# Causal attention of a two-layer decoder: the weighting of the values as three fp32r products of split halves in place of one fp32 product

### Which function is being tuned?

```python
x = x + _L1_attn_ref(_layernorm(x), Wq, bq, Wkv, bkv, Wo)

def _L1_attn_ref(x, Wq, bq, Wkv, bkv, Wo):
    q = (x @ Wq + bq).reshape(Bsz, Tlen, NUM_HEADS, HEAD_DIM)
    kv = x @ Wkv + bkv
    k, v = (kv[..., :HEAD_DIM], kv[..., HEAD_DIM:])
    q = jnp.transpose(q, (0, 2, 1, 3)) + pe
    k = k + pe
    scores = jnp.einsum('bhqd,bkd->bhqk', q, k) * scale
    scores = jnp.where(causal, scores, jnp.finfo(scores.dtype).min)
    probs = jax.nn.softmax(scores, axis=-1)
    attn = jnp.einsum('bhqk,bkd->bhqd', probs, v)
    return jnp.transpose(attn, (0, 2, 1, 3)).reshape(Bsz, Tlen, NUM_HEADS * HEAD_DIM) @ Wo
```

### What does the change do?

The values and each turned chunk are held as a rounded half and the remainder (hi and lo, both fp32r). A chunk's weighting becomes hi*hi, lo*hi and hi*lo. ScalarE writes the hi half of all four turned chunks, VectorE the lo half, out of the same PSUM bank. The values are split once for each batch, in two pieces (ScalarE and VectorE) placed in F_ITEMS and in head 22.

```diff
@@ turned chunks, ScalarE
-            def d_turned(gh, k):
+            def d_turned_hi(gh, k):
                 hd = Head(gh)
                 act.wait_ge(t_mm, hd.c0 + k + 1)
                 act.wait_ge(v_mm, Head(gh - 1).c0 + k + 1)
                 lo = hd.chunk(k) * P
-                a.copy(pT[k][:, lo:S], bank[D_T[k % 2]][:, lo:S]).then_inc(pT_act, 1)
+                a.copy(pT_hi[k][:, lo:S], bank[D_T[k % 2]][:, lo:S]).then_inc(pT_hi_s, 1)
@@ order of ScalarE in one head
-                d_turned(gh, 0)
+                d_turned_hi(gh, 0)
+                d_turned_hi(gh, 1)
                 follow(do, start)
                 exp_scores(gh + 1, 0) if more else follow(do, D_FILL[0])
-                d_turned(gh, 2)
+                d_turned_hi(gh, 2)
                 exp_scores(gh + 1, 1) if more else follow(do, D_FILL[1])
+                d_turned_hi(gh, 3)
                 exp_scores(gh + 1, 2) if more else follow(do, D_FILL[2])
@@ turned chunks, VectorE
-            def d_turned(gh, k):
+            def d_turned_lo(gh, k):
                 hd = Head(gh)
-                dve.wait_ge(t_mm, hd.c0 + k + 1)
-                dve.wait_ge(v_mm, Head(gh - 1).c0 + k + 1)
+                dve.wait_ge(pT_hi_s, hd.c0 + k + 1)
                 lo = hd.chunk(k) * P
-                v.tensor_copy(pT[k][:, lo:S], bank[D_T[k % 2]][:, lo:S]).then_inc(pT_dve, 1)
+                v.tensor_tensor(pT_lo[k][:, lo:S], bank[D_T[k % 2]][:, lo:S], pT_hi[k][:, lo:S],
+                                ALU.subtract).then_inc(pT_lo_s, 1)
@@ order of VectorE in one head
-                d_turned(gh, 1)
+                d_turned_lo(gh, 0)
+                d_turned_lo(gh, 1)
                 if more:
                     max_scores(gh + 1, 0)
...
                     d_query(gh + 2)
+                d_turned_lo(gh, 2)
                 if more:
                     max_scores(gh + 1, 1)
-                d_turned(gh, 3)
+                d_turned_lo(gh, 3)
                 if more:
                     reciprocals(gh + 1, 1)
                     max_scores(gh + 1, 2)
@@ TensorE, d_turn
-                n = 2 * (gh - HEADS) + k // 2
-                if n:
-                    pe.wait_ge(pT_dve if k % 2 else pT_act, n)
+                if k >= 2 or gh > HEADS:
+                    pe.wait_ge(pT_lo_s, hd.c0 + k - 1)
@@ TensorE, d_weigh
-                pe.wait_ge(pT_dve if k % 2 else pT_act, 2 * (gh - HEADS) + k // 2 + 1)
-                mm(bank[D_U][:, c * P:S], values[hd.b][:, c, :], pT[k][:, c * P:S], k == 0,
-                   k == NT - 1).then_inc(v_mm, 1)
+                out, l_hi, l_lo = bank[D_U][:, c * P:S], val_hi[hd.b][:, c, :], val_lo[hd.b][:, c, :]
+                pe.wait_ge(pT_hi_s, hd.c0 + k + 1)
+                mm(out, l_hi, pT_hi[k][:, c * P:S], k == 0, False)
+                mm(out, l_lo, pT_hi[k][:, c * P:S], False, False)
+                pe.wait_ge(pT_lo_s, hd.c0 + k + 1)
+                mm(out, l_hi, pT_lo[k][:, c * P:S], False, k == NT - 1).then_inc(v_mm, 1)
@@ the values, ScalarE and VectorE (pieces "values" of F_ITEMS and of head 22)
+            def value_hi(b):
+                act.wait_ge(d_v_full, b + 1)
+                a.copy(val_hi[b][:], v_full[:]).then_inc(d_v_hi, 1)
+            def value_lo(b):
+                dve.wait_ge(d_v_hi, b + 1)
+                v.tensor_tensor(val_lo[b][:], v_full[:], val_hi[b][:], ALU.subtract).then_inc(d_v_ready, 1)
```

More of the change, by code:

```diff
@@ L98 @@
     ("chunk", 14), ("turnx", "D", 0), ("chunk", 15), ("split", "D", 0), ("chunk", 16), ("keys", "D", 0),
-    ("chunk", 17), ("queries", 16), ("chunk", 18), ("chunk", 19), ("queries", 17), ("chunk", 20), ("chunk", 21),
+    ("chunk", 17), ("values", 0), ("queries", 16), ("chunk", 18), ("chunk", 19), ("queries", 17), ("chunk", 20), ("chunk", 21),
     ("scores", 16, 0), ("chunk", 22), ("scores", 16, 1), ("chunk", 23), ("scores", 16, 2), ("scores", 16, 3)]
@@ L104 @@
     19: [[("turnx", "D", 1)], [], []], 20: [[("split", "D", 1)], [], []], 21: [[("keys", "D", 1)], [], []],
+    22: [[("values", 1)], [], []],
     24: [[("x_add", "D", 0)], late_d[0], late_d[1]], 25: late_d[2:5], 26: late_d[5:8], 27: late_d[8:11],
@@ L211, in build @@
                           for k, n in enumerate(("hi", "lo")))
-        values = [at(f"values{b}", [P, NT, P], VAL_AT + 2 * b * KB2) for b in range(B)]
+        val_hi, val_lo = ([at(f"val_{n}{b}", [P, NT, P], VAL_AT + (2 * b + k) * KB2, F32R) for b in range(B)]
+                          for k, n in enumerate(("hi", "lo")))
+        v_full = sb("v_full", [P, NT, P])
         w_hi, w_lo = ([sb(f"w_{n}{p}", [P, P], F32R) for p in range(2)] for n in ("hi", "lo"))
@@ L218, in build @@
                         for m, n in enumerate(("hi", "lo")))
-        pT = [at(f"pT{k}", [P, S], PT_AT + 2 * k * KB2) for k in range(NT)]
         uT = [sb(f"uT{p}", [P, S]) for p in range(2)]
@@ L287, in build @@
         tok_mm, tok_hi_s, tok_ready = sem("tok_mm"), sem("tok_hi"), sem("tok_ready")
-        k_hi_s, keys_ready, d_k_mm, d_k_full, d_v_mm, d_v_ready = (sem(n) for n in (
-            "k_hi", "keys_ready", "d_k_mm", "d_k_full", "d_v_mm", "d_v_ready"))
+        k_hi_s, keys_ready, d_k_mm, d_k_full, d_v_mm, d_v_full, d_v_hi, d_v_ready = (sem(n) for n in (
+            "k_hi", "keys_ready", "d_k_mm", "d_k_full", "d_v_mm", "d_v_full", "d_v_hi", "d_v_ready"))
         w_hi_s, w_ready, r_mm, q_first, q_hi_s, q_ready = (sem(n) for n in (
@@ L293, in build @@
             "s_mm", "max_ready", "exp_done", "denom_ready", "rdenom_ready", "probs_ready"))
-        t_mm, pT_hi_s, pT_lo_s, pT_act, pT_dve, v_mm, u_ready, o_mm = (sem(n) for n in (
-            "t_mm", "pT_hi", "pT_lo", "pT_act", "pT_dve", "v_mm", "u_ready", "o_mm"))
+        t_mm, pT_hi_s, pT_lo_s, v_mm, u_ready, o_mm = (sem(n) for n in (
+            "t_mm", "pT_hi", "pT_lo", "v_mm", "u_ready", "o_mm"))
         h_mm, h_gelu, y_mm = (sem(n) for n in ("h_mm", "h_gelu", "y_mm"))
@@ L689, in m_gates_piece @@
                 a.copy(gT[b][:], bank[LATE_BANK[b]][0:NE, :]).then_inc(m_gT, 1)
+            def value_hi(b):
+                act.wait_ge(d_v_full, b + 1)
+                a.copy(val_hi[b][:], v_full[:]).then_inc(d_v_hi, 1)
             do = {"turnx": turnx, "tokens": tokens, "F_gate": f_gate, "hidden": f_gelu, "chunk": lambda n: f_gelu(n + 2),
+                  "values": value_hi,
                   "E_q": e_q_piece, "E_exp": e_exp_piece, "E_t": e_t_piece,
@@ L872, in keys @@
                     dve.wait_ge(d_v_mm, b + 1)
-                    v.tensor_tensor(values[b][:], tiled(bank[V_BANK[b]]),
-                                    row("D_bv").unsqueeze(1).to_broadcast((P, NT, P)), ALU.add).then_inc(d_v_ready, 1)
+                    v.tensor_tensor(v_full[:], tiled(bank[V_BANK[b]]),
+                                    row("D_bv").unsqueeze(1).to_broadcast((P, NT, P)), ALU.add).then_inc(d_v_full, 1)
+            def value_lo(b):
+                dve.wait_ge(d_v_hi, b + 1)
+                v.tensor_tensor(val_lo[b][:], v_full[:], val_hi[b][:], ALU.subtract).then_inc(d_v_ready, 1)
             def tokens(b):
@@ L1067, in x_turned_lo @@
                                 ALU.subtract).then_inc(pT_lo_s, 1)
-            def d_turned(gh, k):
+            def d_turned_lo(gh, k):
                 hd = Head(gh)
-                dve.wait_ge(t_mm, hd.c0 + k + 1)
-                dve.wait_ge(v_mm, Head(gh - 1).c0 + k + 1)
+                dve.wait_ge(pT_hi_s, hd.c0 + k + 1)
                 lo = hd.chunk(k) * P
-                v.tensor_copy(pT[k][:, lo:S], bank[D_T[k % 2]][:, lo:S]).then_inc(pT_dve, 1)
+                v.tensor_tensor(pT_lo[k][:, lo:S], bank[D_T[k % 2]][:, lo:S], pT_hi[k][:, lo:S],
+                                ALU.subtract).then_inc(pT_lo_s, 1)
             do = {"stats": ln_stats_of, "hat": ln_hat_of, "split": split_z, "keys": keys, "tokens": tokens, "x_add": x_add,
+                  "values": value_lo,
                   "F_gate": f_gate, "F_split": f_split, "F_out": f_out, "E_s": e_s_piece,
@@ L1423, in scores @@
                     if n == NT * HEADS + 1:
-                        pe.wait_ge(d_v_ready, 1)
+                        pe.wait_ge(d_v_full, 1)
                     dst, n = bank[D_S[j % 2]], hd.keys(i)
```

### What does the profiler show before the change?

One profiled execution on the slowest core, in us unless ns is written; L12 is line 12 of the kernel. 1 busy time (PEld: TensorE's weight loads), 2 busy tenths in 40 slices (PEclk: granted clock), 3 DMA queues, 4 the chain that ended last, 5 costly groups with the idle time before them and its releaser, 6 DMA issues.

```text
span 551.6 us, 8992 instructions
## 1 busy us (share of the span) xinstructions
PE 498.1 (90%) x3156; PEld 420.6 (76%) x3156; DVE 313.3 (57%) x868; ACT 269.5 (49%) x576; POOL 192.2 (35%) x290
## 2 busy tenths in 40 slices
PE   4977788999999999998899999989888999889997
PEld 2875777887878778787787777767666788879996
DVE  5467667776777677833536766676783232541121
ACT  2124565556665656655335453535323546464442
POOL 3223333432343233531525776766643211000000
PEclk9997899999999999999999999999897999999999
DMA  8900000000000003001700000000000000000000
GB/s 234 277 1 1 0 2 0 2 1 1 1 1 2 1 3 85 0 1 42 199 1 2 19 21 6 14 20 21 19 1 0 1 2 2 0 1 20 1 1 20
DMA packets 17441, 14.17 MB, mean 26 GB/s; under 512 B 2899, under 2 KB 14325, under 8 KB 17397
## 3 DMA queue, kind: packets, MB, share of 16 engines
q1 hardware_dynamic: 17397, 13.60, 8.9%
HBM read 13.07 MB, written 0.52 MB: 25 GB/s over the span
## 4 chain that ended last, share of the span: by engine, by line
PE 58%; DVE 23%; issue 7%; POOL 5%; ACT 5%; DMA 1%; POOLq 0%; ACTq 0%; DVEq 0%
PE psum L1270 49%; DVE neg_max L1045 6%; PE psum L1440 5%; DVE pT_lo L1066 3%; POOL probs L485 3%; PE psum L1469 2%; DVE xhat L843 2%; ACT probs L742 2%; DVE rdenom L1060 1%; POOL rstd L439 1%; DVE bn L832 1%; PE psum L1284 1%; DVE denom L1056 1%; DVE q_full L1032 1%; ACT pT_hi L751 1%
## 5 line engine op out<-in xcount | busy, mean ns | idle before, releaser
L485 POOL TENSOR_SCALAR probs<-probs,rdenom 128x589 f32<-128x589 f32 (+4 forms) x128 | 82.7, 650 | 159.8 <-DVE rdenom L1060 158.2
L742 ACT ACTIVATE probs<-psum,neg_max 128x592 f32<-128x592 f32 (+4 forms) x128 | 82.2, 642 | 101.2 <-DVE neg_max L1045 100.9
L1045 DVE TENSOR_REDUCE neg_max<-psum 128x1 f32<-128x592 f32 (+4 forms) x128 | 80.0, 626 | 35.6 <-PE psum L1270 35.3
L1270 PE MATMUL psum<-k_hi,q_hi 128*128 128x296 f32 (+1 forms) x192 | 70.3, 366 | 4.5 <-ACT probs L742 4.0
L1270 PEld LDWEIGHTS psum<-M_w,h_full 128*128 128x128 f32 x512 | 66.7, 191 | 5.7
L646 ACT ACTIVATE h_full<-psum,M_b 128x512 f32<-128x512 f32 x64 | 43.9, 687 | 53.3 <-PE psum L1270 52.8
L1066 DVE TENSOR_TENSOR pT_lo<-psum,pT_hi 128x512 fp32r<-128x512 f32 (+1 forms) x80 | 53.1, 680 | 29.0 <-ACT pT_hi L751 28.8
L1270 PE MATMUL psum<-M_w,h_full 128*128 128x128 f32 x512 | 67.1, 274 | 0.0
L1270 PE MATMUL psum<-k_lo,q_hi 128*128 128x296 f32 (+1 forms) x192 | 59.9, 312 | 0.0
L1270 PE MATMUL psum<-k_hi,q_lo 128*128 128x296 f32 (+1 forms) x192 | 59.7, 311 | 0.0
L1270 PE MATMUL psum<-z_hi,w_hi 128*128 128x512 f32 x120 | 57.4, 478 | 1.9 <-DVE z_hi L851 1.5
(11 more groups left out here) (240 smaller groups left out, 916.9 us busy)
## 6 DMA issues: line engine op xcount, KB each, us to landing
M_w<-M_w_dram SPq DMA_DIRECT2D x8, 256.0 KB, 2.6
F_W1e<-F_W1e_dram SPq DMA_DIRECT2D x4, 256.0 KB, 3.0
F_W2e<-F_W2e_dram SPq DMA_DIRECT2D x4, 256.0 KB, 3.1
consts<-consts_dram SPq DMA_DIRECT2D x1, 524.5 KB, 5.6
x<-x_dram SPq DMA_DIRECT2D x2, 256.0 KB, 3.2
X_WqT<-X_WqT_dram SPq DMA_DIRECT2D x1, 512.0 KB, 7.3
X_WkT<-X_WkvT_dram SPq DMA_DIRECT2D x1, 512.0 KB, 8.6
X_WvT<-X_WkvT_dram SPq DMA_DIRECT2D x1, 512.0 KB, 6.6
```

What stands on the lines that cost most here:

```text
L485: g.tensor_scalar(probs[hd.p][:, i, 0:n], probs[hd.p][:, i, 0:n], rdenom[:, hd.p, i:i + 1], 1.0, ALU.mult, ALU.mult).then_inc(probs_ready, 1)
L742: a.activation(dst, src, ACT.Exp, bias=neg_max[:, hd.p, i:i + 1], accum_out=sums[:, hd.p, i:i + 1]).then_inc(exp_done, 1)
L1045: v.tensor_reduce(neg_max[:, hd.p, i:i + 1], scores, axes, ALU.max, negate=True).then_inc(max_ready, 1)
L1270: return nc.tensor.matmul(out, lhsT, rhs, start=start, stop=stop, skip_group_check=True)
```

### How fast was the old version?

| what | value |
|---|---|
| median of 3 executions | 553.85 us (553.76 to 554.77) |
| profiled execution | 553.6 us, span 551.6 us, mean granted clock 0.981 |
| PE busy | 498.1 us, 90% of the span |
| PEld / DVE / ACT / POOL busy | 76% / 57% / 49% / 35% |
| chain that ended last | PE 58%, DVE 23%, issue 7%, POOL 5%, ACT 5% |
| window 294 to 330 us (first causal heads) | PE busy 35.93, DVE 26.38, ACT 17.54, POOL 27.10 us of 36; clock 1.00 |
| window 330 to 370 us | PE busy 37.59, DVE 26.77, ACT 17.52, POOL 25.89 us of 40; clock 1.00 |
| window 370 to 408 us | PE busy 33.95, DVE 27.67, ACT 16.01, POOL 23.64 us of 38; clock 0.96 |
| window 408 to 441 us | PE busy 29.26, DVE 13.88, ACT 13.71, POOL 9.30 us of 33; clock 0.90 |
| one causal head without late pieces, first turn to the next head's first turn | 340.77 to 348.08 us, 7.31 us |

### Faster or slower?

The kernel now needs 3.9% more time.

The changed kernel takes 575.29 us (median of 4, 574.02 to 577.55) against 554.04 us before (median of 4). The ratio is 1.0386, 95% interval 1.035 to 1.0421: it is 21.3 us slower. The profiled execution took 577.55 us, span 575.5 us, granted clock 0.970; it is the slowest of its four, and it stands 23.9 us above the profiled execution of the kernel before, 2.6 us more than the median difference.

The account below looks back on a forecast made before the run. The prediction took TensorE to bound the plain causal heads; the serial PSUM emptying would add 1.3 us a head, a little less with late pieces, so sixteen heads at about 1 us give 16 us: 569.5 us, 80% range 558 to 581.

Parts of the forecast that it names:

- TensorE bounded the plain heads, with next to no slack for the exponential of the second tile: Plain causal heads: TensorE never stops in a 7.31 us head; next head's last scores issue 0.15 us after that exponential.
- The products gain 0.15 us a head, 2.4 us in all: Widest chunk's weighting: three fp32r products cost 0.79 us against 0.92 for fp32; narrow chunks gain nothing.
- Each engine gets 0.9 us more a head, and that work would fit: the order costs, not the amount: ScalarE and VectorE emptying PSUM: each handles four chunks instead of two, in series, delaying second-tile exponential and last weighting.
- Going round the loop gives 8.6 us for a head without late pieces, 1.3 more: Engine loop of one causal head: following the delayed calls once around gives about 8.6 us, 1.3 more than before.
- Heads with late pieces lose a little less; 16 heads at about 1 us give 16 us; 569.5 us: All sixteen causal heads: late-piece heads already have TensorE slack, so lose less; total loss 16 us, time 569.5 us.
- A lower clock would add to the loss: Granted clock: more idle time could lower it and add to the loss; no size given.

Follow-up runs that it names:

- ScalarE's order: Changed kernel with ScalarE's hi half of chunk 3 moved ahead of the exponential of the next head's second tile: 558.74 us, ratio 1.0079.
- both orders moved: Changed kernel with ScalarE's chunk 3 hi half ahead of the second tile's exponential and VectorE's second-tile maximum ahead of chunk 2's lo half: 554.79 us.

### Why was the prediction right, and where it was short?

**The main cause.** The kernel became 21.3 us slower because the hi half (ScalarE) and then the lo half (VectorE) of the turned probabilities were put into a loop between the engines at places where other engines waited for what stood behind them. It is shown from both sides. With this emptying of PSUM alone, and the old fp32 product, the kernel took 575.55 us, the whole loss. With all the work of the change kept and only two calls moved in the programs of ScalarE and VectorE, it took 554.79 us, as long as before the change (ratio 1.0004, 0.9981 to 1.0027). The amount is not quite free: with the three products but one copy for each chunk, the remainders of the probabilities left out, it took 552.03 us, so in a good order the added emptying still costs 2.8 us.

**TensorE bounded the plain heads, with next to no slack for the exponential of the second tile.** Right. Before, a head without late pieces took 7.30 us with TensorE never idle; after, the same head took 8.47 us. TensorE waited 0.49 us ahead of the fourth tile's scores, some 0.15 us for the last subtraction, and some 0.41 us in the turning of the next head, for the second tile's probabilities. That third wait was not foreseen: VectorE's reciprocal stands behind the last subtraction. The three make 1.05 of the 1.17 us. The waits of PEld, whose loads lead the products, and of the products themselves in the kernel after, window 300 to 460 us (us in total, times, longest):

```profile
PEld psum L1288 <- ACT probs L750: 9.9, 13, 1.0
PEld psum L1288 <- DVE pT_lo L1088: 9.6, 16, 2.1
...
PE psum L1288 <- ACT probs L750: 6.1, 10, 0.7
```

Before, the wait of the loads for the exponential was nearly as long (8.7 us, 11 times, window 300 to 437 us), but it reached the products in three places only. The products' row of the kernel before, window 295 to 441 us:

```profile
PE psum L1270 <- ACT probs L742: 3.4, 3, 2.1
```

The like of the wait for the subtraction, a wait of the loads for a copied chunk, came to 0.6 us in all before, once.

**The products gain 0.15 us a head, 2.4 us in all.** Near in the sum, not in the place. With the three products and the split values, but one copy for each chunk as before, the kernel took 552.03 us, 1.7 us less than before (ratio 0.9961), and the stretch of 15 heads shrank by 2.65 us. But the eight steps of heads 16 to 24, at a clock of 1.00, shrank by 0.23 us together, 0.03 a head: in a plain head of it TensorE stood some 0.3 us for the second tile's exponential, where the longer fp32 products before left no gap. The other 2.42 us came later, where this execution also ran more at the full clock (means of 0.93 over 27 us and 0.90 over 16, against 0.87 over 28 and 0.91 over 17 before). With the two levels that is about 3.3 us less at the low one, which can hold up to 1.7 of the 2.42. So the sum may agree in part by luck. An fp32 product of 512 columns held TensorE 0.92 us, an fp32r product that follows another 0.23 to 0.24 us. The Trainium skill, page "FP8 and Floating Point Precision", section "TensorE Precision Notes", says that true FP32 takes four passes through the array; the trace agrees, 0.92 against 4 x 0.23. Three fp32r products over 512 columns took 0.79 us and not 0.69, as the first of a group holds TensorE longer (0.31 to 0.34 us), and at 128 columns three products take 0.37 us where the fp32 one took 0.22.

**Each engine gets 0.9 us more a head, and that work would fit: the order costs, not the amount.** Right in the main, and it carries the result; the amount kept 2.8 us, as said above. With ScalarE's rounding of the last chunk moved ahead of one exponential, for which the engine sat idle 2.4 us, the kernel took 558.74 us, 16.6 us less than the changed kernel. With the second tile's maximum also ahead of a subtraction, it took 554.79 us. So about four fifths of the loss was the last chunk's rounding and subtraction, which ran in series behind the exponential, and most of the rest, 3.95 us, was the subtraction ahead of the maximum.

**Going round the loop gives 8.6 us for a head without late pieces, 1.3 more.** Close: 8.47 us, 1.17 more. The eight steps of heads 16 to 24, among them some with small pieces, lost 1.31 us each.

**Heads with late pieces lose a little less; 16 heads at about 1 us give 16 us; 569.5 us.** This is the step that failed. Late pieces are small pieces of later stages put between. If the first nine heads, with few or small ones, stand for plain heads at 1.3 us, 16 us in all leave about 0.6 us for each of the other seven. The five steps with the late pieces lost 1.55 us each (56.30 to 64.03 us), more than the 1.31 us of the steps before them; the last two lost 0.31 us together. A lower clock can hold part of the five (next point), not all. The idle time that TensorE had there before was not free slack, it seems: its two longest waits for an exponential stood there, 2.07 us ending at 392.27 and 1.10 us ending at 414.38, and an exponential comes from the engines that got more work. With ScalarE's one call moved, at the same mean clock as before (0.94), the late steps lost 0.42 us each and the eight steps before them 0.44, so they were hardly cheaper; with both calls moved the late steps lost nothing (56.10 us). Head 16 and the 15 steps behind it lost 19.9 us together in the profiled executions, where 16 were reckoned; this is 3.9 of the 5.8 us by which the median lies above 569.5. The rest is not traced to a place; the profiled execution had also lost 4.07 us ahead of the causal heads.

**A lower clock would add to the loss.** It can have done so, in the late heads; the prediction named it and put nothing for it into the sum. Windows of the kernel after:

```profile
379.00:411.00 32.00, 24.99 (x161) 20.73 (x159) 19.78 (x55) 14.00 (x45) 17.56 (x29) 0.95 0.04 9
411.00:443.00 32.00, 24.04 (x130) 19.50 (x131) 23.08 (x81) 11.79 (x37) 14.26 (x22) 0.84 0.03 9
```

Before, the same heads ran in two windows of 28 us at 1.00 and 0.87. With the two levels of 2.4 and 1.2 GHz, a mean of 0.895 over 64 us is 13.4 us at the low one, and 0.935 over 56 us is 7.3 us. The 6.1 us more at half speed can hold at most 3.1 of the 7.7 us lost. At least 4.6 us are left, 0.93 a step: above the 0.6 that was reckoned, but below the 1.31 of heads 16 to 24. So whether late heads lose more or less than plain ones at an equal clock is open; the split was not measured further. TensorE waited before the clock fell. The kernel after, and then the kernel before:

```profile
427.00:431.00 4.00, 2.34 (x16) 1.78 (x15) 3.20 (x12) 1.48 (x6) 1.60 (x3) 1.00 0.00 0
431.00:435.00 4.00, 2.06 (x8) 1.80 (x8) 3.69 (x24) 1.29 (x4) 0.22 (x1) 0.72 0.00 0
```

```profile
388.00:392.00 4.00, 2.19 (x14) 1.43 (x13) 3.90 (x8) 0.46 (x1) 2.08 (x4) 1.00 0.00 0
392.00:396.00 4.00, 3.73 (x11) 2.56 (x12) 2.75 (x15) 1.99 (x8) 2.88 (x6) 0.57 0.00 0
```

The kernel with the emptying of PSUM alone had a low clock too (0.87 from 376 to 442 us); the two kernels with calls moved had 0.94, as the kernel before. In heads 16 to 24 the clock stood at 1.00 before and after, so the 10.5 us lost there owe nothing to it.

### What carries over to other kernels?

When a copy is split into two that follow each other on two engines, the price can lie in their place far more than in their busy time (here 20.5 of 21.3 us went with two moved calls, and the added work in a good order cost 2.8): look at what stands behind each in its engine's program and who waits for that. A call belongs into the time in which its engine sits idle for something else (2.4 us of ScalarE here), ahead of that wait, if its own input is there earlier. And an engine's idle time is slack only against work on other engines that does not feed its wait: the heads in which TensorE had idle time were hardly cheaper here (with one call moved, 0.42 us a head at a mean clock of 0.94, against 0.44 in the heads before them at 1.00).

### What did the runs show of the hardware?

A subtraction out of PSUM costs VectorE no more than a plain copy out of PSUM: at 512 columns of four bytes the copy before took 0.68 us and the subtraction after 0.69 us, while a copy from SBUF to SBUF of the same size (q_hi) took 0.43 us. The Trainium skill, page "VectorE: DVE Perf Modes", section "Why PSUM operands drop a tier", says that a PSUM operand holds fp32 work at the single rate; the traces agree.

The granted clock fell ahead of the causal heads in three of the six profiled executions, with none of the change run up to there: to 0.77 over 7 us in the changed kernel, to 0.89 and 0.83 over 270 to 280 us with ScalarE's order and with both orders moved. In the kernel before and in the other two it stayed at 1.00. TensorE had stood 2.62 us just before it fell in the changed kernel, but it also stood 3.03 us in the kernel with the emptying alone, where it did not fall. The fall cost about 1.6 us in the changed kernel. Single executions of the kernel before ranged from 552.86 to 558.91 us in 21, so a difference of a few microseconds between two single executions need not come from an edit.
